# Routed experts of a mixture layer: hidden rows and weights split into f16 parts earlier, weights loaded by groups, four expert numbers a load

## The edit

The table has 79 tiles instead of 80 (an expert without rows now gets one tile). The weights come in four groups of four experts, w13 and w2 together, with a semaphore for each group; a group is split in six steps (four of w13, one for each half of w2). Steps 0 to 9 run among the shared gates, 10 to 17 among the shared outputs, 18 to 23 in the first six turns of the tile loop. PE waits for a group's parts at the group's first tile. The hidden rows are split before they are turned: ACT writes the high and DVE the low f16 part beside each other, and three f16 transposes put them into one PSUM bank, from which one ACT copy of 384 columns takes them. The last 48 hidden columns are turned with both parts interleaved (96 rows), and the 48 rows of w2 lie twice in 96 partitions, so the down product has five matmuls (3 of 128 rows, 2 of 96) instead of six. Rows are turned four tiles ahead instead of three, into two PSUM banks in turn. The expert numbers are read four at a time, after the turned rows of every fourth tile, where each tile had a read of its own at its start. The results of row tiles 9, 10 and 11 are summed later among the shared products.

```diff
-XT = T * K1 // P + E1
+XT = T * K1 // P + E1 - 1
+XW = XT + 1
...
-        w2b = R7.take(F1 - P, E1, 2, D, dt=F16)
+        w2b = R7.take(2 * FB, E1, 2, D, dt=F16)
         R7.at -= (E1 - DG) * D
-        w2b_raw = R7.take(F1 - P, E1 // DG, DG, D)
+        w2b_raw = R7.take(2 * FB, E1 // DG, DG, D)
...
-        h1T = wo_flat[:, 8 * D:10 * D].bitcast(F16).rearrange("p (u a n) -> p u a n", u=2, a=2)
+        LAST_TWO = E1 - 2
+        w13_last = wv_flat[:, 8 * D:8 * D + 2 * GU].rearrange("p (e c n) -> p e c n", e=2, c=DC)
+        hh = wo_flat[:, 4 * D:4 * D + 2 * F1].bitcast(F16).rearrange("p (u n a) -> p u n a", u=2, a=2)
+        ident16 = wo_flat[:, 6 * D:6 * D + P // 2].bitcast(F16)
+        hT = wo_flat[:, 8 * D:8 * D + 3 * P].bitcast(F16).rearrange("p (u a n) -> p u a n", u=2, a=3)
+        turned16 = ps[5][:, 0:3 * P // 2].bitcast(F16)
...
-        RESULT_AT = {(1, 5): (0, 1, 2, 3), (2, 1): (4,), (2, 3): (5,), (2, 5): (6, 7, 8, 9), (3, 1): (10,), (3, 2): (11,)}
+        RESULT_AT = {(1, 5): (0, 1, 2, 3), (2, 1): (4,), (2, 3): (5,), (2, 5): (6, 7, 8), (3, 1): (9,), (3, 3): (10, 11)}
...
-        SPLIT_AFTER = [range(0), range(0), range(0, 2), range(2, 4), range(4, 7), range(7, E1)]
+        GSTEPS = DG + 2
+        STEPS = E1 // DG * GSTEPS
+        SPLIT_AFTER = [range(0), range(0), range(0, 2), range(2, 4), range(4, 7), range(7, 10)]
         assert len(SPLIT_AFTER) == FC
+        SPLIT_LATER = [range(10, 12), range(12, 14), range(14, 16), range(16, 18)]
+        SPLIT_IN = {j: 18 + j for j in range(STEPS - 18)}
+
+        def split(k):
+
+            g, i = divmod(k, GSTEPS)
+            e = DG * g + i
+            if i < DG:
+                raw = w13_raw[:, e] if e < LAST_TWO else w13_last[:, e - LAST_TWO]
+                return w13[:, e, 0], w13[:, e, 1], flat(raw)
+            at = slice(DG * g, DG * (g + 1))
+            if i == DG:
+                return w2a[:, at, 0], w2a[:, at, 1], w2a_raw[:, g]
+            return w2b[:, at, 0], w2b[:, at, 1], w2b_raw[:, g]
+
+        def overlaid(k):
+
+            g, i = divmod(k, GSTEPS)
+            if i >= DG:
+                return k - GSTEPS
+            return k - 2 if i >= 2 else k - GSTEPS + 2
...
-            for half, landed in ((slice(0, E1 // 2), ffn_in), (slice(E1 // 2, E1), w13_in)):
+            for g in range(E1 // DG):
+                at = slice(DG * g, DG * (g + 1))
                 for c in range(DC):
-                    sp.dma_start(w13_raw[:, half, c], io["w13T"][c * P:(c + 1) * P, half]).then_inc(landed, 16)
-            sp.dma_start(w2a_raw.rearrange("p a b d -> p (a b) d"), io["w2T"][:, 0:P, :].rearrange("e f d -> f e d")).then_inc(w2_in, 16)
-            sp.dma_start(w2b_raw.rearrange("p a b d -> p (a b) d"), io["w2T"][:, P:F1, :].rearrange("e f d -> f e d")).then_inc(w2_in, 16)
+                    if DG * (g + 1) < E1:
+                        sp.dma_start(w13_raw[:, at, c], io["w13T"][c * P:(c + 1) * P, at]).then_inc(w_in[g], 16)
+                    else:
+                        sp.dma_start(w13_raw[:, DG * g:LAST_TWO, c], io["w13T"][c * P:(c + 1) * P, DG * g:LAST_TWO]).then_inc(w_in[g], 16)
+                        sp.dma_start(w13_last[:, :, c], io["w13T"][c * P:(c + 1) * P, LAST_TWO:E1]).then_inc(w_in[g], 16)
+                sp.dma_start(w2a_raw[:, g], io["w2T"][at, 0:P, :].rearrange("e f d -> f e d")).then_inc(w_in[g], 16)
+                for x in range(2):
+                    sp.dma_start(w2b_raw[x:2 * FB:2, g], io["w2T"][at, P:F1, :].rearrange("e f d -> f e d")).then_inc(w_in[g], 16)
...
-            pe.wait_ge(lo_done, 4 * UNITS + SGU + E1)
-
             experts = {}
 
             def expert_in(j):
-                experts[j % 4] = pe.value_load(etab[0:1, j:j + 1], min_val=0, max_val=E1 - 1)
-
-            def rows_in(j, u):
-
-                pe.wait_ge(gathered[u], 16 * (j // 4 + 1) + 16 * PAIRS // XGBUF)
-                upto(pe, xs_lo, j - 1)
+                experts.update(zip(range(j, j + 4), nc.values_load_multi_w_load_instructions(
+                    etab[0:1, j:j + 4], engines=[mybir.EngineType.PE], min_val=0, max_val=E1 - 1, bass_reorder=False,
+                    skip_runtime_bounds_check_because="the table is a count of experts, kept to the last expert's number")[1]))
+
+            def rows_in(j):
+
+                pe.wait_ge(gathered[j % 4], 16 * (j // 4 + 1) + 16 * PAIRS // XGBUF)
                 for c in range(DC):
-                    last = pe.transpose(ps[0][:, c * P:(c + 1) * P], xs[:, u, c * P:(c + 1) * P], ident[:, :])
+                    last = pe.transpose(ps[3 * (j % 2)][:, c * P:(c + 1) * P], xs[:, j % 4, c * P:(c + 1) * P], ident[:, :])
                 last.then_inc(xsT_ps, 1)
 
-            def up_proj(e, lhs, bank):
+            def up_proj(j):
+                if j < E1 and j % DG == 0:
+                    pe.wait_ge(lo_done, 4 * UNITS + SGU + j // DG * GSTEPS + DG)
+                upto(pe, xs_lo, j)
+                e = experts[j]
                 for c in range(DC):
                     for x, w in PARTS:
-                        last = pe.matmul(ps[bank][:, 0:2 * F1], lhs[:, x, c * P:(c + 1) * P],
+                        last = pe.matmul(ps[1 + j % 2][:, 0:2 * F1], xsT[:, j % 4, x, c * P:(c + 1) * P],
                                          w13[:, bass.ds(e, 1), w, c * 2 * F1:(c + 1) * 2 * F1].rearrange("p a f -> p (a f)"),
                                          start=(c == 0 and x == w), stop=(c == DC - 1 and x == 1))
-                return last
...
+                last.then_inc(gu1_ps, 1)
+
+            def turn_h(j):
+                upto(pe, hh_lo, j)
+                for x in range(2):
+                    pe.transpose(turned16[:, x * P:(x + 1) * P], hh[:, j % 2, 0:P, x], ident16)
+                pe.transpose(turned16[0:2 * FB, 2 * P:3 * P], hh[:, j % 2, P:F1].rearrange("p n a -> p (n a)"), ident16).then_inc(h1T_ps, 1)
+
+            def down_proj(j):
+                if j < E1 and j % DG == 0:
+                    pe.wait_ge(lo_done, 4 * UNITS + SGU + (j // DG + 1) * GSTEPS)
+                upto(pe, y1_rd, j - 2)
+                upto(pe, h1T_rd, j)
+                e, out = experts[j], ps[6 + j % 2][:, 0:D]
+                for x, w in PARTS:
+                    pe.matmul(out, hT[:, j % 2, x], w2a[:, bass.ds(e, 1), w].rearrange("p a d -> p (a d)"), start=(x == w), stop=False)
+                for w in range(2):
+                    last = pe.matmul(out, hT[0:2 * FB, j % 2, 2], w2b[:, bass.ds(e, 1), w].rearrange("p a d -> p (a d)"), start=False, stop=(w == 1))
+                last.then_inc(y1_ps, 1)
 
             def routed(j):
+                turn_h(j)
                 if j + 2 < XT:
-                    expert_in(j + 2)
...
+                    up_proj(j + 2)
+                if j + 4 < XT:
+                    rows_in(j + 4)
+                if j + 3 < XT and (j + 3) % 4 == 0:
+                    expert_in(j + 3)
+                down_proj(j)
+
+            expert_in(0)
+            rows_in(0)
+            rows_in(1)
+            upto(pe, xs_lo, 0)
+            rows_in(2)
+            up_proj(0)
+            upto(pe, xs_lo, 1)
+            rows_in(3)
+            up_proj(1)
             upto(pe, ys_rd, TPB - 1)
-            pe.transpose(ps[5][:, P:2 * P], ident[:, :], ident[:, :])
-            pe.wait_ge(lo_done, 4 * UNITS + SGU + E1 + 2 * E1 // DG)
+            pe.transpose(turned16[:, 2 * P:3 * P], ident16, ident16)
             for j in range(XT):
                 routed(j)
...
+            def high(k):
+                if k % GSTEPS == 0:
+                    act.wait_ge(w_in[k // GSTEPS], 16 * (2 * DC + 3 if k // GSTEPS == E1 // DG - 1 else DC + 3))
+                if overlaid(k) >= 0:
+                    act.wait_ge(lo_done, 4 * UNITS + SGU + overlaid(k) + 1)
+                hi, _, raw = split(k)
+                nc.scalar.activation(hi, raw, ACT.Copy, scale=UP_W).then_inc(hi_done, 1)
+
             for c in range(FC):
                 shared_gate(0, c)
-                for e in SPLIT_AFTER[c]:
...
+                for k in SPLIT_AFTER[c]:
+                    high(k)
 
             def shared_out(t):
                 upto(act, ys_ps, t)
                 nc.scalar.activation(sh0[:, t] if t < TPB else sh[:, t - TPB], ps[4 + t % TPB][:, 0:D], ACT.Copy,
                                      scale=gate1[:, t:t + 1]).then_inc(ys_rd, 1)
 
-            act.wait_ge(w2_in, 32)
...
+            for t in range(TPB):
+                shared_out(t)
+                for k in SPLIT_LATER[t]:
+                    high(k)
+
+            def rows_out(j):
                 upto(act, xsT_ps, j)
                 upto(act, gu1_ps, j - 4)
-                nc.scalar.activation(xsT[:, u, 0], ps[0][:, 0:D], ACT.Copy, scale=UP_X).then_inc(xsT_rd, 1)
...
+                nc.scalar.activation(xsT[:, j % 4, 0], ps[3 * (j % 2)][:, 0:D], ACT.Copy, scale=UP_X).then_inc(xsT_rd, 1)
+
+            def gate_out(j):
+                upto(act, gu1_ps, j)
```

(168 more changed lines are left out.)

24 lines of the change are left out of this document (removed).

## The computation

```python
shared = _silu_and_mul(x @ shared_gate_up_w.T) @ shared_down_w.T
shared = shared * jax.nn.sigmoid(x @ sgate_w.T)
routing_weights = softmax(x @ gate_w.T); topk_w, topk_ids = top_k(routing_weights, 4)
for e in range(16):                       # H = 256, I = 176
    coef = sum(where(topk_ids == e, topk_w, 0), -1)
    h = _silu_and_mul(x @ w13[e].T)       # (2I, H)
    acc += (h @ w2[e].T) * coef[:, None]  # (H, I)
out = shared + acc
```

## The kernel as it stood

| what | value |
|---|---|
| time, median of 3 runs | 1290.73 us (1289.63 to 1290.9) |
| profiled execution, its time / its span | 1294.32 us / 1291.9 us |
| granted TensorE clock, mean | 0.95 of full speed |
| busy: PE / DVE / ACT / POOL | 83% / 68% / 49% / 45% |
| loop over the 80 routed tiles | about 985 to 1197 us of the span |

### Its profile

One profiled execution on the slowest core, in us unless ns is written; L12 is line 12 of the kernel. 1 busy time (PEld: TensorE's weight loads), 2 busy tenths in 40 slices (PEclk: granted clock), 3 DMA queues, 4 the chain that ended last, 5 costly groups with the idle time before them and its releaser, 6 DMA issues.

```text
span 1291.9 us, 21406 instructions
## 1 busy us (share of the span) xinstructions
PE 1074.2 (83%) x6172; PEld 681.0 (53%) x6172; DVE 877.5 (68%) x2254; ACT 634.9 (49%) x1616; POOL 577.9 (45%) x561
## 2 busy tenths in 40 slices
PE   4957799607897897998999898899865999998996
PEld 3535444204565665766667665577533555554553
DVE  4586268764888697687677889976454555555466
ACT  1532245335567657667766655677353333333221
POOL 0477267302554445455454544555202333331675
PEclk9988999858999999999999999999887999999999
DMA  9784699571222132121010000020271333332343
GB/s 345 277 252 172 182 304 325 211 267 49 97 95 69 59 107 78 46 74 38 26 58 13 34 33 34 34 101 1 100 206 47 102 99 103 101 102 79 114 127 110
DMA packets 92475, 150.76 MB, mean 117 GB/s; under 512 B 11408, under 2 KB 64272, under 8 KB 89552
## 3 DMA queue, kind: packets, MB, share of 16 engines
q1 hardware_dynamic: 82384, 121.12, 28.2%
q0 software_dynamic: 9984, 28.32, 7.8%
HBM read 104.25 MB, written 45.15 MB: 116 GB/s over the span
## 4 chain that ended last, share of the span: by engine, by line
PE 42%; DVE 16%; ACT 12%; issue 10%; POOL 6%; DMA 4%; DVEq 4%; ACTq 2%; POOLq 1%; SPq 1%
PE ps L1157 6%; PE ps L1170 5%; PE ps L992 5%; ACT arena L1395 4%; POOL wvo L2202 4%; PE ps L1052 3%; PE ps L1021 3%; PE ps L1005 2%; PE ps L1040 2%; PE ps L813 2%; PE ps L1163 2%; ACT arena L1372 2%; PE ps L875 2%; PE ps L895 2%; DMA arena<-in_w2T 2%
## 5 line engine op out<-in xcount | busy, mean ns | idle before, releaser
L2173 POOL TENSOR_TENSOR arena<-arena 128x512 f32<-128x512 f32 x128 | 162.6, 1287 | 204.5 <-ACT arena L1372 204.2
L2180 POOL TENSOR_TENSOR arena<-arena 64x512 f32<-64x512 f32 x128 | 146.5, 1144 | 144.9 <-DVE arena L1844 141.1
L992 PE MATMUL ps<-arena 128*128 128x512 f16 x768 | 182.4, 388 | 22.9 <-ACT arena L1372 22.9
L2197 POOL DMA_INDIRECT wvo<-xn_d,idx x80 | 75.8, 947 | 191.0 <-PE ps L1151 175.3
L992 PEld LDWEIGHTS ps<-arena 128*128 128x128 f16 x768 | 74.7, 100 | 123.5 <-ACT arena L1372 29.3
L1371 ACT ACTIVATE arena<-ps 64x512 f32<-64x512 f32 x128 | 76.1, 594 | 104.7 <-DVE arena L1812 101.2
L1395 ACT ACTIVATE arena<-arena 128x192 f32<-128x192 f32 x256 | 112.7, 444 | 15.7 <-DVEq L1839 15.7
L1005 PE MATMUL ps<-wvo,arena 128*128 128x512 f16 x384 | 95.2, 385 | 14.9 <-issue 11.7
L1021 PE MATMUL ps<-arena 128*128 128x192 f32 x512 | 96.4, 331 | 13.0 <-DVE arena L1818 11.1
L1052 PE MATMUL ps<-wvo,arena 128*128 128x256 f16 x768 | 97.8, 280 | 3.7 <-DVE arena L1856 3.3
L1812 DVE TENSOR_TENSOR arena<-ps,wvo 128x512 f32<-128x512 f32 x128 | 83.4, 682 | 14.7 <-PE ps L992 12.5
(11 more groups left out here) (285 smaller groups left out, 2124.8 us busy)
## 6 DMA issues: line engine op xcount, KB each, us to landing
arena<-z_d SPq DMA_DIRECT2D x16, 1024.0 KB, 5.8
arena<-wqk_d SPq DMA_DIRECT2D x16, 1024.0 KB, 5.2
arena<-in_wgu SPq DMA_DIRECT2D x32, 384.0 KB, 5.3
y_d<-wvo SPq DMA_DIRECT2D x80, 128.0 KB, 1.7
z_d<-wvo SPq DMA_DIRECT2D x8, 1024.0 KB, 4.2
z_d<-wvo SPq DMA_DIRECT2D x2, 4096.0 KB, 28.0
arena<-in_wdn SPq DMA_DIRECT2D x32, 192.0 KB, 6.7
arena<-in_w13T SPq DMA_DIRECT2D x4, 1408.0 KB, 14.1
```

The costliest lines, as they stand in the source:

```text
L992: last = pe.matmul(ps[s][:, :], wqk[gg][:, s * DC + c, w, hh * DH:(hh + 1) * DH], hx[bb][:, :, x, c * P:(c + 1) * P], start=(c == 0 and w ...
L2173: nc.gpsimd.tensor_tensor(qk_s[:, s], qk_s[:, s], sin, ALU.mult).then_inc(sin_done, 1)
L2180: nc.gpsimd.tensor_tensor(pm[u][rows, at:at + SEQ].rearrange("p (t n) -> p t n", t=TPB), pp[u][rows, :, at:at + P], ri[rows].unsqueeze(2). ...
```

## Timing with the edit

The edit saved 5.9% of the run time.

The kernel after takes 1214.03 us (median of 8 runs, 1211.32 to 1218.34) against 1290.73 us (8 runs, 1288.65 to 1293.35). The ratio is 0.9406, with a 95% interval of 0.9392 to 0.9421: 76.7 us faster. The forecast was 1245 us with a range of 1229 to 1260 us, so the sign was right and the gain was more than half as large again. The eight runs of the kernel after lie 7.0 us apart, 0.6%, which is more than the 0.1% named at the start; a difference of 2 or 3 us between two kernels is not settled by four runs of each.

The account below looks back on a forecast made before the run. PE was taken to bound the tile loop. The terms 29 + 14 + 3 - 2 + 1 = 45 us gave about 1246 us; the prediction was 1245 us, with a range of 1229 to 1260 us.

Parts of the forecast that it names:

- What bounds the kernel: Tile loop: PE was taken as the bound, busy for 181.48 of 200 us at full clock.
- The size of a turn: Tile loop: a turn was to fall from 2.59 to about 2.25 us, saving 27 us over 80 turns.
- one down matmul: Down product in the tile loop: one of six matmuls goes, saving 0.14 us a turn.
- a stall: Before the next tile: about 0.28 us for an expert number read and DVE's product; about 0.2 us was to go.
- the split steps left in it: First turns of the tile loop: six weight split steps there were to give about 2 us back.
- The start: Ahead of the loop: tiles start near 966, 14 us saved, and 3 us more from the clock.
- the stage behind the loop: After the loop: it keeps its length and moves with the loop; later sums may give 1 us.
- the sum of 45 us: Whole kernel: total forecast gain, 29 + 14 + 3 - 2 + 1 us.
- wait for DVE's product: Before the next tile: PE awaits DVE's product, named with the number read in a stall of about 0.28 us.
- The transposes: Hidden rows in the loop: three f16 transposes cost about what two f32 ones do, bounded by weight loads.
- the clock: Ahead of the loop: PE's clock falls for less long, saving 3 us.
- The slower side: Tile loop: added split and 384-column copy form a cycle, turn 2.9 us, about 1299 us; chance of slower 0.03.

## Review

### Why the gain was larger than forecast

**What bounds the kernel.** The forecast said that PE bounds the tile loop, and that the time to win was in its idle parts and in the start. That was right. After the change PE is busy for 110.00 of 110 us in the loop, and a turn is 1.83 us instead of 2.64 us on the mean.

**The size of a turn was the step that failed.** The forecast took 0.34 us out of a turn, 0.14 us for one down matmul and 0.2 us of a stall, and came from 2.59 to 2.25 us. The turn became 1.83 us. Over 79 turns the 0.42 us are 33 us, and the old turn was 2.64 us on the mean, not 2.59 us, which is 4 us more. So the loop gave 63.6 us where 27 us were forecast, 29 us less 2 us for the split steps left in it. The start gave 1 us less than forecast and the stage behind the loop 3 us less, and that makes the 32 us by which the sum of 45 us fell short of the 77.4 us between the spans.

The main cause of the measured gain is that the loop fell from 211.35 us for 80 turns to 147.77 us for 79. The runs and the traces divide the 0.81 us of a turn (means over the loop) like this:

| what a turn lost | us | from |
|---|---|---|
| a read of the table, with its range check, in every turn | 0.28 | four unchecked numbers a read, alone in the kernel before: a turn of 2.36 instead of 2.64 us, 1269.21 us |
| change of the weights' height, 128 to 48 rows and back | 0.26 | all weights on 128 rows on top of that: 2.10 us, 1250.07 us |
| one down matmul fewer | 0.13 | traces: 0.68 us for six on 128 rows, 0.55 us for five |
| up product to the down product, without the wait for the low part | 0.08 | traces: 0.98 and 0.90 us |
| three f16 transposes for two f32 ones | 0.05 | traces: 0.22 and 0.17 us |

The five sum to 0.80 us. The first two rows are experiments; the last three are read from traces, and no run took them alone.

**One spacing hid two things.** The forecast took the down product as six matmuls about 0.14 us apart, and so gave the change one spacing; the two changes of height it put at nothing. A matmul of 256 columns follows the one before at 0.11 us. The rest of the mean was two gaps of 0.1 us, where a 48-row weight followed one of 128 rows and the next transpose followed the 48-row weight. With the 48 columns interleaved in two parts as 96 rows, both gaps are gone, and that (0.26 us) is worth more than the matmul that was saved (0.13 us). The proof works both ways: with the last two matmuls cut to 48 rows, and nothing else, the new kernel went from 1214.03 to 1234.07 us; with all six on 128 rows the old one with four numbers a read went from 1269.21 to 1250.07 us. The Trainium skill has a rule that bears on this, in TensorEngine Tiling (Array Packing), section Key Properties: changing the tiling mode drains the engine. The page does not say that a weight of 48 rows is such a change, and no run here shows the mode. What the traces show would fit it: at each change to or from 48 rows the weight load waits 0.2 us and the matmul comes 0.1 us late, and between 128 and 96 rows there is no gap.

**The read of the expert number.** The forecast saw a stall of 0.28 us in a turn, put it down to this read and to a wait for DVE's product, and gave the change 0.2 us of it. With four numbers a read, alone in the old kernel, a turn lost 0.28 us, 22.6 us in all. Put back alone in the new kernel, one read in every turn cost 26.5 us (1240.54 us), and only the operation behind the read was late. A read of four numbers in every fourth turn leaves no idle time on PE. The wait for DVE's product was none: with all weights on 128 rows the transpose started before DVE had ended.

What is not shown is which part of the read costs the time. The old read is a load of 0.30 us and a range check; the new one is a load of 0.33 us and no check. In one old turn the load starts at 1054.56 us, the check begins at 1054.93 us, the next operation can begin only at 1055.21 us, and the next matmul starts at 1055.32 us, 0.48 us after the last one at 1054.84 us. Without the read that distance was 0.20 us, so the load alone would have been over about in time. That is an estimate from these starts: the check may be most of the 0.28 us, and one unchecked number in every turn was not run. The Trainium skill, DMA: Bandwidth & Descriptors, section Latency and other measured facts, gives about 600 ns as the floor of a tensor load; the loads here have 0.30 to 0.33 us in the traces, and the measurement decides.

**Hidden rows split before they are turned.** In the old order the down product began 0.16 us after DVE had written the low part of the same tile, a true just-in-time wait, but it cost only about 0.08 us a turn. The rival view that this was the main cost fell. In the new order the turned rows also stand between the up and the down product, so the 0.08 us may come from that place as much as from the earlier split; no run takes the two apart.

**The transposes.** The forecast let three f16 transposes cost as much as two f32 ones, on the ground of their weight loads. They take 0.17 us against 0.22 us, so this was slightly too careful; the old pair took 0.25 us, 0.03 us of it next to the change of height.

**The start.** The forecast gave 14 us for tiles that start sooner and 3 us for the clock. The first turn begins 16.2 us sooner, but the weight loads are issued 2.1 us sooner too, in lines that the change leaves alone. Counted from that issue, the first turn begins 60.0, 58.6 and 58.2 us later in the three traces that have the old order ahead of the loop, and 45.5 to 46.0 us later in the four that have the new one. So 12 to 14 us came from the change, and the 17 us were 3 to 5 us too many. The granted clock was 0.50 from 970 to 985 us before, where PE had stood idle for 19.05 us, and 1.00 from 970 us on after, where it had stood idle for 3.65 us; it fell in the kernel after too, to a mean of 0.83 from 960 to 970 us. The six steps left to the first turns give back 3.5 us, against 2 us forecast, and are still right there: with all steps ahead of the loop the first turn began 6.0 us later.

**The stage behind the loop.** The forecast had it 1 us shorter. It is 94.1 us before and 96.5 us after, but no gain or loss is shown by that: in the other traces it is 94.4 and 97.3 us with the old kernel's stage and 94.8 to 99.5 us with the new one's. With the sums back at their old places the kernel took 1217.44 us, so no run shows that they cost anything. Where the scatter comes from stays open.

**The slower side.** A cycle over ACT and DVE from the added split and the 384-column copy that would make a turn 2.9 us did not form. In 110 us of the loop ACT is busy for 83.40 us and DVE for 84.42 us, and PE waits for neither.

### What to carry to other kernels

Divide a group of matmuls by their single starts before you give it a mean spacing: a gap at one place and a steady rate look the same in a mean, and only the gap can be removed whole. Where a short contraction stands between full ones, give it rows enough to be handled as full height (96 of 128 were enough here), by placing both parts of an operand in one weight; that removed two gaps and one matmul at once. Read table values in groups, away from the point of use, when the engine that reads them bounds the loop, and look in the trace at what a checked read adds behind its load.

### What the runs showed of the hardware

- A 48-row weight between 128-row weights costs PE about 0.1 us on its way in and 0.1 us on its way out; a 96-row weight costs neither (turns of 2.04 and 1.83 us). In the loop only 48, 96 and 128 rows were run.
- The shared down product, which the change leaves alone, has 64-row weights among its 128-row ones (f32, two matmul records for each weight and 256 columns). Its records follow each other at 0.22 us, and at 0.31 and 0.32 us in each pair behind a change of height, into 64 rows and out again, in both kernels. That is 0.39 us in a row tile, over 16 row tiles at most some 6 us, an estimate from these spacings; what it would give back was not run.
- Fewer rows did not mean less time: with 48 instead of 96 rows in two matmuls of a tile the kernel took 20 us longer.
- One unchecked read of four table values in every fourth turn cost PE nothing that the trace shows; one checked value in every turn cost 0.28 us a turn in the old order and 0.34 to 0.37 us in the new. The load itself took 0.30 us for one value and 0.33 us for four.
- At full clock matmuls of 256 columns followed each other at 0.11 us and those of 352 columns at 0.15 us, with a weight load between each pair; f16 transposes of 128 columns at 0.06 us, f32 ones at 0.11 us.
